# Head scores of two attention layers: three bfloat16 parts on 96 rows of TensorE become two 12-bit parts in float32r on two 64-row halves

### What is the reference?

```python
def xattn(x, y, Wq, bq, Wkv, bkv, Wo, bo):          # 16 heads of 16; y is the context, 1601 rows of 192
    q = (einsum('bld,ed->ble', x, Wq) + bq).reshape(b, l, 16, 16)
    kv = (einsum('bmc,ec->bme', y, Wkv) + bkv).reshape(b, m, 16, 32)
    k, v = kv[..., :16], kv[..., 16:]
    att = softmax(einsum('blhd,bmhd->blmh', q, k) * 16 ** -0.5, axis=2)
    return einsum('bld,ed->ble', einsum('blmh,bmhd->blhd', att, v).reshape(b, l, 256), Wo) + bo

x = x + attn(layernorm(x), ...)                      # x: 2048 x 256 float32; one head of 256
x = x + xattn(layernorm(x), ctx_768, ...)
x = x + ffn(layernorm(x), ...)                       # 16 heads of self-attention, then 8 experts, 2 taken
```

### What was edited?

Each number is cut into two parts, the first of 12 bits by a multiplication by 4097 and two subtractions, kept as float32. Three products of parts (high·high, high·low, low·high) give 48 rows for a head; two heads lie on partitions 0 to 47 and 64 to 111, with two rows for the negative maximum behind each (50). The matmuls read them as float32r. The scores of the second computation alternate between the halves; the units take the 32 of the lower half first, then the 32 of the upper. The quarter of the keys is rounded up to an even number (402 for 1601 keys), so that quarters overlap. ScalarE has one copy for a cut instead of three, VectorE two operations, GpSimd one. The number of units, of score matmuls, of Exps and of V products is the same. The buffers get allocations of their own.

```diff
-ROWS = 6 * DH
-MROWS = 3
-Q_PARTS = (0, 0, 0, 1, 1, 2)
-K_PARTS = (0, 1, 2, 0, 1, 0)
+HALF = 64
+NPAIR = HG // 2
+ROWS = 3 * DH
+MROWS = 2
+CUT = 4097.0
+Q_PARTS = (0, 0, 1)
+K_PARTS = (0, 1, 0)
+LOADS = 2 * len(K_PARTS)
...
-        KA, a = carve(0, [HG, N], BF16)
-        KB, a = carve(a, [HG, N], BF16)
-        Q, a = carve(a, [NCH, HG, CH], BF16)
+        KA = stage.enter_context(nc.sbuf_tensor("KA", [P, NPAIR, N], F32))
+        KB = stage.enter_context(nc.sbuf_tensor("KB", [P, NPAIR, N], F32))
+        Q = stage.enter_context(nc.sbuf_tensor("Q", [P, NCH, NPAIR, CH], F32))
...
+                    pool.memset(KA[:, :, :], 1.0).then_inc(ka1_s, 1)
...
+                    def low_part(j):
+                        size = kch[split[j][1]][1] if split[j][0] == "K" else CH
+                        pool.wait_ge(p2_s, j + 1)
+                        pool.tensor_tensor(PRT[:, j % 4, 1, 0:size], F[:, j % 2, 0:size],
+                                           PRT[:, j % 4, 0, 0:size], ALU.subtract).then_inc(p3_s, 1)
...
+                    def high_part(j):
+                        dve.wait_ge(r1_s, j + 1)
+                        dve.scalar_tensor_tensor(PRT[:, j % 4, 0, 0:size], F[:, j % 2, 0:size], CUT,
+                                                 R[:, j % 2, 0:size], ALU.mult, ALU.subtract).then_inc(p2_s, 1)
...
+                            dve.scalar_tensor_tensor(R[:, j % 2, 0:size], F[:, j % 2, 0:size], CUT,
+                                                     F[:, j % 2, 0:size], ALU.mult, ALU.subtract).then_inc(r1_s, 1)
...
-            quarter = [keys * i // 4 for i in range(5)]
+            quarter = keys // 4 + keys % 4 % 2 + (keys // 4 + keys % 4 % 2) % 2
+            quarters = [min(quarter * i, keys - quarter) for i in range(4)]
...
+            def unit_of(n):
+                n %= UNITS
+                return n // 32, n // 16 % 2, n // 4 % 4, n % 4
...
-                            lo, hi = quarter[k], quarter[k + 1]
-                            pe.matmul(bank[:, 0:hi - lo], Q[0:ROWS, q % NCH, head, tile * P:(tile + 1) * P],
-                                      source[0:ROWS, head, lo:hi], start=True, stop=True).then_inc(mx_s, 1)
+                            lo, at = quarters[k], half * HALF
+                            pe.matmul(bank[:, 0:quarter],
+                                      Q[at:at + ROWS, q % NCH, pair, tile * P:(tile + 1) * P].bitcast(F32R),
+                                      source[at:at + ROWS, pair, lo:lo + quarter].bitcast(F32R),
+                                      start=True, stop=True).then_inc(mx_s, 1)
...
-                        for h in (2 * pair, 2 * pair + 1):
-                            mm = pe.matmul(PS[0:rows, h, :], KA[0:ROWS + MROWS, h, kt * P:kt * P + rows],
-                                           Q[0:ROWS + MROWS, c, h, :], start=True, stop=True)
+                        for half in range(2):
+                            r = slice(half * HALF, half * HALF + ROWS + MROWS)
+                            mm = pe.matmul(PS[0:rows, 2 * pair + half, :],
+                                           KA[r, pair, kt * P:kt * P + rows].bitcast(F32R),
+                                           Q[r, c, pair, :].bitcast(F32R), start=True, stop=True)
                         mm.then_inc(s_s, 1)
```

More of the change, by code:

```diff
@@ L16 @@
 F32 = mybir.dt.float32
-BF16 = mybir.dt.bfloat16
+F32R = mybir.dt.float32r
 ALU = mybir.AluOpType
@@ L48 @@
 R1V, R2V, R2O, R3V, R3O, RG1, RBE1, RG2, RBE2 = range(9)
+CROSS_STATS = (0, 1, 3, 5)
 def build(nc, x, ctxT, wpack, wkv, we, wg, bcols, brows, bg, bexp, out):
@@ L76, in build, with carve @@
         rstd = sb("rstd", [P, NT])
-        ones = sb("ones", [P, NT])
+        cuts = sb("cuts", [P, NT])
         CTXO = sb("CTXO", [P, NT, D])
         ctxT_sb = CTXO[:, :, :].rearrange("p t d -> p (t d)")[:, 0:2 * CTX].rearrange("p (c t) -> p c t", c=2)
[L81 to L86, removed]
+        rs = sb("rs", [P, 2])
+        nmax = sb("nmax", [P, 2])
+        nbias = sb("nbias", [P, 2])
+        rr = sb("rr", [P, 2])
+        stage = ExitStack()
+        def carve(at, shape):
+            words = 1
             for d in shape:
-                n *= d
-            words = n * (2 if dt == BF16 else 4) // 4
-            assert at + words <= ARENA, (at, words)
+                words *= d
+            assert at + words <= arena.shape[1], (at, words)
             v = arena[:, at:at + words]
-            if dt == BF16:
-                v = v.bitcast(BF16)
             names = "abcd"[:len(shape)]
@@ L106, in build @@
         xt = x.rearrange("(t p) d -> p t d", p=P)
+        arena = stage.enter_context(nc.sbuf_tensor("arena_a", [P, 21200], F32))
         qT, a = carve(0, [DC, N])
@@ L186, in _ @@
                 pool.memset(ident[:, :], 0.0).then_inc(const_rdy, 1)
-                pool.memset(identb[:, :], 0.0).then_inc(const_rdy, 1)
                 pool.memset(mhalf[:, :], -0.5).then_inc(const_rdy, 1)
[L189 to L193, removed]
+                pool.memset(cuts[:, :], CUT).then_inc(const_rdy, 1)
+                pool.wait_ge(const_rdy, 3)
+                pool.affine_select(out=ident[:, :], in_=ident[:, :], compare_op=ALU.not_equal, fill=1.0,
+                                   base=0, pattern=[[-1, P]], channel_multiplier=1).then_inc(const_rdy, 1)
                 for g in range(NCH):
@@ L345, in _ @@
             def _(pe):
-                pe.wait_ge(const_rdy, 6)
+                pe.wait_ge(const_rdy, 4)
                 def unit(u):
@@ L431, in _ @@
                 tile(NT - 1, 1, False, False, True)
-        KA, a = carve(0, [HG, N], BF16)
-        KB, a = carve(a, [HG, N], BF16)
-        Q, a = carve(a, [NCH, HG, CH], BF16)
-        V, a = carve(a, [NT, D])
-        VG, a = carve(a, [NT, HG, 2 * DH])
+        stage.close()
+        KA = stage.enter_context(nc.sbuf_tensor("KA", [P, NPAIR, N], F32))
+        KB = stage.enter_context(nc.sbuf_tensor("KB", [P, NPAIR, N], F32))
+        Q = stage.enter_context(nc.sbuf_tensor("Q", [P, NCH, NPAIR, CH], F32))
+        arena = stage.enter_context(nc.sbuf_tensor("arena_h", [P, 14200], F32))
+        V, a = carve(0, [NT, D])
+        VG, a = carve(a, [NT, HG, 2 * DH])
+        mxs, a = carve(a, [2, 16, 4])
+        nm, a = carve(a, [16])
+        nt, a = carve(a, [16])
+        nu, a = carve(a, [16])
+        mparts, a = carve(a, [8, 16])
+        rc, a = carve(a, [4, HG])
+        mrow, a = carve(a, [P])
+        warm, a = carve(a, [2])
         p_at = a
@@ L443, in build @@
         U, a = carve(a, [CH])
[L444 to L451, removed]
         F, b = carve(p_at, [2, CH])
         R, b = carve(b, [2, CH])
-        PRT, b = carve(b, [4, 3, CH], BF16)
-        assert b <= ARENA - 512
+        PRT, b = carve(b, [4, 2, CH])
         def heads_layer(tag, keys, wq, wo, bq, bk, rv, ro, w_prev):
@@ L463, in heads_layer @@
             sname = lambda n: sem(f"{tag}_{n}")
-            qscr = nc.dram_tensor(f"{tag}_q_parts", [3, D, N], BF16).ap()
-            kscr = nc.dram_tensor(f"{tag}_k_parts", [3, D, keys], BF16).ap()
+            qscr = nc.dram_tensor(f"{tag}_q_parts", [2, D, N], F32).ap()
+            kscr = nc.dram_tensor(f"{tag}_k_parts", [2, D, keys], F32).ap()
             kch = [(n * CH, min(CH, keys - n * CH)) for n in range(-(-keys // CH))]
@@ L517, in heads_layer @@
             split = [u for u in units if u[0] in "KQ"]
-            pe_s, act_s, dve_s, stat_s, mv_s, var_s, rstd_s, h_s, p1_s, r1_s, p2_s, p3_s, one_s = (
-                sname(n) for n in ("pe", "act", "dve", "stat", "mv", "var", "rstd", "h", "p1", "r1",
-                                   "p2", "p3", "one"))
+            pe_s, act_s, dve_s, stat_s, mv_s, var_s, rstd_s, h_s, r1_s, p2_s, p3_s, one_s, ka1_s = (
+                sname(n) for n in ("pe", "act", "dve", "stat", "mv", "var", "rstd", "h", "r1",
+                                   "p2", "p3", "one", "ka_one"))
             st_s = [sname(f"st{i}") for i in range(4)]
@@ L531, in stored, with heads_of, load_k, load_q @@
                     sp.wait_ge(st_s[i % 4], 16 * (i // 4 + 1))
-            def load_k(sp, g, to, lo, hi, loaded, blocks=range(6)):
+            def heads_of(scr, part, g, half):
+                first = (g * HG + half * NPAIR) * DH
+                return scr[part, first:first + NPAIR * DH, :].rearrange("(h d) t -> d h t", h=NPAIR)
+            def load_k(sp, g, to, lo, hi, loaded, blocks=range(LOADS)):
                 for b in blocks:
[L536 to L541, removed]
-                for b in blocks:
[L543 to L546, removed]
+                    half, b = divmod(b, len(K_PARTS))
+                    at = half * HALF + b * DH
+                    sp.dma_start(to[at:at + DH, :, lo:hi],
+                                 heads_of(kscr, K_PARTS[b], g, half)[:, :, lo:hi]).then_inc(loaded, 16)
+            def load_q(sp, g, c, blocks=range(LOADS)):
+                for b in blocks:
+                    half, b = divmod(b, len(Q_PARTS))
```

(112 more changed lines are left out.)

7 lines of the change are left out of this document (removed).

### What did one profiled run look like?

One profiled execution on the slowest core, in us unless ns is written; L12 is line 12 of the kernel. 1 busy time (PEld: TensorE's weight loads), 2 busy tenths in 40 slices (PEclk: granted clock), 3 DMA queues, 4 the chain that ended last, 5 costly groups with the idle time before them and its releaser, 6 DMA issues. The chain is left out here.

```text
span 2021.5 us, 28688 instructions
## 1 busy us (share of the span) xinstructions
PE 1956.3 (97%) x9860; PEld 780.3 (39%) x9860; DVE 1485.2 (73%) x2786; ACT 1102.7 (55%) x1294; POOL 162.5 (8%) x330
## 2 busy tenths in 40 slices
PE   7999999899999999999988999999999999999798
PEld 3766764233333333333353233333323333324444
DVE  2323225888888888888168999999989999962867
ACT  2121225166766666767761566666666766776111
POOL 1000001400000000000004000000000000001511
PEclk9999999599999999999996899999999999999899
DMA  4000003420130120110055030230023011001000
GB/s 145 0 0 0 0 0 93 100 34 9 33 42 9 35 42 9 21 21 1 1 133 86 1 40 17 39 42 9 9 41 40 9 25 25 1 1 42 0 16 27
DMA packets 52857, 60.61 MB, mean 30 GB/s; under 512 B 10728, under 2 KB 46064, under 8 KB 52592
## 3 DMA queue, kind: packets, MB, share of 16 engines
q1 hardware_dynamic: 52720, 58.80, 14.7%
HBM read 44.39 MB, written 13.99 MB: 29 GB/s over the span
## 5 line engine op out<-in xcount | busy, mean ns | idle before, releaser
L910 DVE TENSOR_REDUCE arena<-PS 128x1 f32<-128x512 f32 (+2 forms) x2048 | 1178.6, 628 | 137.2 <-PE PS L1003 132.7
L967 ACT ACTIVATE arena<-PS 128x1024 f32<-128x1024 f32 (+1 forms) x928 | 899.7, 1021 | 386.8 <-PE PS L1030 383.4
L1003 PE MATMUL PS<-arena 96*128 96x512 bf16 (+2 forms) x2048 | 664.8, 374 | 10.1 <-PEq L555 5.4
L1030 PE MATMUL PS<-arena 99*128 99x512 bf16 (+1 forms) x1856 | 557.3, 383 | 8.1 <-issue 6.7
L1047 PE MATMUL PS<-arena 128*32 128x512 f32 (+1 forms) x3712 | 496.6, 607 | 1.0 <-ACT arena L967 1.0
L1003 PEld LDWEIGHTS PS<-arena 96*128 96x128 bf16 x2048 | 185.0, 97 | 615.4 <-DVE arena L910 467.4
L1030 PEld LDWEIGHTS PS<-arena 99*128 99x128 bf16 (+1 forms) x1856 | 177.8, 99 | 194.3 <-ACT arena L967 40.6
L1047 PEld LDWEIGHTS PS<-arena 128*32 128x32 f32 (+1 forms) x3712 | 73.2, 108 | 164.3 <-issue 153.1
L378 PE MATMUL PS<-arena 128*128 128x512 f32 x256 | 120.0, 593 | 0.0
L1407 PE MATMUL PS<-arena 128*128 128x512 f32 x256 | 114.8, 602 | 0.0
L400 PE MATMUL PS<-arena 128*128 128x256 f32 x512 | 113.1, 379 | 0.0
(11 more groups left out here) (135 smaller groups left out, 981.7 us busy)
## 6 DMA issues: line engine op xcount, KB each, us to landing
arena<-c_q_parts SPq DMA_DIRECT2D x96, 64.0 KB, 2.9
arena<-s_k_parts SPq DMA_DIRECT2D x24, 256.0 KB, 9.0
arena<-s_q_parts SPq DMA_DIRECT2D x96, 64.0 KB, 5.2
arena<-s_k_parts SPq DMA_DIRECT2D x48, 128.0 KB, 4.8
arena<-c_k_parts SPq DMA_DIRECT2D x24, 200.1 KB, 6.9
c_q_parts<-arena SPq DMA_DIRECT2D x8, 384.0 KB, 4.4
s_k_parts<-arena SPq DMA_DIRECT2D x8, 384.0 KB, 2.6
s_q_parts<-arena SPq DMA_DIRECT2D x8, 384.0 KB, 5.9
```

The lines of the kernel that those rows point to most:

```text
L910: dve.tensor_reduce(mxs[:, slot, n % UNITS // 4, n % 4:n % 4 + 1], bank[:, 0:size], AX.X, ALU.max).then_inc(md_s, 1)
L967: act.activation(PX[0:rows, i % 2, 2 * pair:2 * pair + 2, :], PS[0:rows, 2 * pair:2 * pair + 2, :], ACT.Exp, scale=DH ** -0.5).then_inc(ex ...
L1003: pe.matmul(bank[:, 0:hi - lo], Q[0:ROWS, q % NCH, head, tile * P:(tile + 1) * P], source[0:ROWS, head, lo:hi], start=True, stop=True).the ...
L1030: mm = pe.matmul(PS[0:rows, h, :], KA[0:ROWS + MROWS, h, kt * P:kt * P + rows], Q[0:ROWS + MROWS, c, h, :], start=True, stop=True)
```

### How fast was the old version?

| | us |
|---|---|
| time, median of 2 runs (2024.59 to 2025.65) | 2025.12 |
| span of the profiled execution (its own time) | 2021.5 |
| PE busy | 1956.3 (97%) |
| DVE busy | 1485.2 (73%) |
| ACT busy | 1102.7 (55%) |
| POOL busy | 162.5 (8%) |

### What was expected?

VectorE was taken to bound the heads once TensorE's slot shrank; of its 122 us idle (64 in "c", 58 in "s") two thirds, 80 us, would be gained and the cut cost nothing: 1945 us from 2025, range 1905 to 2010 us.

### Faster or slower?

Change in run time: +6.9%.

The changed kernel took 2164.51 us (2158.13 to 2170.88, 2 runs) against 2025.12 us: a ratio of 1.069 (1.066 to 1.073), slower by 139 us where 80 us of gain were forecast. The executions of a kernel with long stretches at a low clock differ by up to some per cent, so what is read from a trace belongs to the time of the execution traced, here 2170.88 us.

What follows compares the result with a forecast made beforehand.

Steps and rivals of the forecast that it cites:

- The failed step: In the head slots of "c" and "s": TensorE falls from about 2.75 to 2.3 us a slot, so VectorE alone sets the pace.
- The term for TensorE's slot: In a head slot: 6 x 0.22 us of score-like matmuls plus 1.0 us of V products, 2.3 us of TensorE.
- The six steps that were put at 0.22 us each: In a head slot: eight score-like matmuls take six times 0.22 us, as two scores on different halves run side by side.
- a float32r matmul might cost more than one pass: Strongest rival, head slots: 0.45 us a matmul, 3.7 us of TensorE a slot, about 2400 us; slower had chance 0.13.
- The smaller form: Milder rival, head slots: halves do not overlap or weight loads show; TensorE stays at 2.75 us, time near 2025 us.
- The term for the cut: Cutting queries and keys: two ScalarE copies fewer, a GpSimd subtraction and a third more bytes to store; nothing, within 10 us.

### Why was the prediction wrong?

**The main cause.** The prediction forecast 1945 us and the kernel took 2164.5 us, 139 us more than before, because TensorE ran at 1.2 GHz for 483 us of the span instead of 127 us. A slot of the heads (one tile of 128 keys) took about 3.0 us at 2.4 GHz and 4.68 us at 1.2 GHz in cross-attention, so of each microsecond at 1.2 GHz about 0.36 us are lost; the 356 us more make some 127 us, worked out, of the 139 us. The clock stayed low since the change halved the rows that score matmuls use (96 and 99 to 48 and 50) and sent the maximum units through one half of the array one behind the other. The rows were shown by runs that are alike in halves, order, format and slots: with 36 rows 1842 us at 1.2 GHz (2712 us in that execution), with 48 rows, the change, 483 us (2171 us), with 62 rows 181 us (2058 us). Halving the rows in the kernel before, in bfloat16 and without halves, made 2572 us out of 2025 us, with 1274 us at 1.2 GHz. The order of the units was shown by letting them alternate between the halves: 2048.7 us, 193 us at 1.2 GHz. The format counts as well, whether by itself or by its shorter slots (2.49 against 2.71 us): the change with the same rows, halves and order in bfloat16 spent only 210 us at 1.2 GHz, so 48 rows alone don't make the loss; they do it together with float32r and this order, or without halves. By what measure of TensorE's work the clock is granted stays open, also because a run with the second computation's scores on all 128 rows spent 1647 us at 1.2 GHz; there each change between 48 and 128 rows cost some 0.3 us.

**The failed step.** "TensorE needs 6 x 0.22 + 1.0 = 2.3 us for a slot. Then VectorE alone sets the pace" took the clock of the trace before, 0.98 and 0.99, as given. In that trace the low clock came with pauses of TensorE and was gone some 5 us after the slots began, and the prediction did not ask whether busy columns on half the rows would bring it back. They did so late: the restarts of the loop over the heads, which stop TensorE for 3.3 to 3.4 us before and for 3.3 and 4.2 us after, were followed by 10 and 7 us at 1.2 GHz before, and by 126 us in cross-attention and 58 us in self-attention after. With 62 rows the same two pauses (3.3 and 4.2 us) were followed by 31 and 7 us. At 1.2 GHz TensorE is the bound again, at 4.7 us a slot, and VectorE's busy share falls to 0.56. The Trainium skill ("TensorE: Matmul & The Clock Gate", the part on the clock gate) says that the gate goes by how busy the engine has been. The traces agree on the two levels; of busyness in the sense of the profile they do not: TensorE is shown busy for 119.00 of 119.00 us and stays at 1.2 GHz.

**The term for TensorE's slot.** Where the clock was at 2.4 GHz the mechanism was right in self-attention and too small: a slot went from 2.84 to 2.71 us, where VectorE alone would need 2.49 us, and TensorE, forecast at 2.3 us, was still the bound. The six steps that were put at 0.22 us each, 1.32 us, took 1.72 us (1402.64 to 1404.36): four took 0.24 us, the first pair 0.34 us and the last, ahead of the V products, 0.43 us. In cross-attention the slot went the other way, from 2.82 to 2.97 us. With the same halves in bfloat16 slots took 2.76 and 2.49 us, VectorE worked without a gap in self-attention, and the kernel took 1969.7 us, inside the predicted range. So float32r adds 0.21 us a slot. A weight load takes 0.19 us instead of 0.10, the second unit of a slot starts 0.58 us after the first instead of 0.45, and VectorE waits 0.23 us a slot in self-attention and 0.46 us in cross-attention. That the longer weight load is the reason is argued from these starts; no run changed it alone.

**The rivals that were named.** That a float32r matmul might cost more than one pass did not come true: a matmul alone on its half follows the one before after 0.24 us at 512 columns (bfloat16: 0.22 us), and two on different halves do run side by side. Its price was added up unevenly too: 3.7 us is 0.95 us above the 2.75 us that the prediction had for the slot, and some 0.85 us only above the 2.84 us that the trace has. The smaller form, that weight loads show and the time stays near 2025 us, came nearer: at 2.4 GHz the slot was 2.71 us, and the two kernels that kept the clock, with 62 rows and with alternating units, took 2053 and 2049 us. Slower had been given a chance of 0.13, but for a mechanism that did not happen; the low clock was not among the ways named.

**The term for the cut.** "Nothing, within 10 us" was too low. The first unit of cross-attention starts at 371.8 us instead of 362.8, and from the end of cross-attention's last Exp to self-attention's first 142.7 us pass instead of 126.7: 25 us in all. Some 15 us of them are TensorE standing still ahead of the first units, 11.5 and 20.8 us instead of 5.4 and 11.5. The low part, left to GpSimd, takes 1.27 us for a 128 x 512 piece, after two VectorE operations of 0.69 us each, and ScalarE waits for it, 70.5 us in sum, before it may refill its buffer of two. The third more bytes are not the reason: in bfloat16, with half the bytes of the change, the pauses were 10.0 and 19.3 us. That GpSimd's part is the reason was not tested.

**How it sums.** Cross-attention's heads, from the first Exp to the end of the last, took 714.6 us instead of 593.1 (+121): about 98 us for some 270 us more at 1.2 GHz, and about 22 us for the slot that is longer at 2.4 GHz, both worked out. The stages ahead of the heads add 25 us. Self-attention's heads took 724.7 us instead of 725.2 (its gain in slots pays for some 70 us at 1.2 GHz). That is 146 of the 147.6 us between the two profiled spans.

### What carries over to other kernels?

Halving the contraction rows left the slot at 2.4 GHz as it was (2.82 us in bfloat16 without halves) but cost the clock: where score matmuls are cut to half the rows, look at the granted clock of the stretch, not at the busy share. Spare rows filled with real products (62 instead of 48) cost nothing in the slot and brought back 111 us; units that alternate between the halves brought back 116 us. The two were not tried together, and whether rows filled with zeros would do was not tried either. A pause of a few microseconds is cheap only as long as what follows it brings the clock back.

### What was not expected of the hardware?

- TensorE, busy for every microsecond by the profile, stayed at 1.2 GHz for 125 us with 48 and 50 rows in float32r, and for over 650 us (from 1330 to 1980 us, clock 0.50) with 48 and 51 rows in bfloat16. It also fell once, among the slots of cross-attention, from 2.4 GHz at 624 us of the changed kernel, without a pause of over 1 us ahead of it.
- Changing between matmuls on 48 and on 128 rows costs about 0.3 us each time at 1.2 GHz. The Trainium skill ("TensorEngine Tiling (Array Packing)", under "Key Properties") says that a change of tiling mode drains TensorE; the trace of the kernel with its scores on 128 rows agrees (0.72 us from a unit to a score for 0.43 us of columns).
- A float32r weight load of 128 columns took 0.18 to 0.19 us at 2.4 GHz, one in bfloat16 0.09 to 0.10 us, and where float32r matmuls follow on the same half the slot is 0.21 us longer than in bfloat16.
